# The second attention's projection as three fp32r products of halves, in place of one fp32 product

### Which function is being tuned?

```python
def _L1_xattn_ref(x, y, y_mask, W, b):
    x_proj = relu(einsum('bxd,ed->bxe', x, W) + b)      # the product that the change touches
    y_proj = relu(einsum('byd,ed->bye', y, W) + b)
    scores = einsum('bxd,byd->bxy', x_proj, y_proj)
    scores = where(y_mask[:, None, :], -inf, scores)
    return einsum('bxy,byd->bxd', softmax(scores), y)

x = x + tanh(g_xattn[0]) * _L0_xattn_ref(_layernorm(x), ctx, ...)
x = x + tanh(g_ffn[0]) * _L0_ffn_ref(_layernorm(x), ...)        # experts, two per row
x = x + tanh(g_xattn[1]) * _L1_xattn_ref(_layernorm(x), ctx, mask, W, b)
x = x + tanh(g_ffn[1]) * _L1_ffn_ref(_layernorm(x), ...)        # MLP with ternary weights
```

### What was edited?

Halves for the projection, and tables that share places.

The weight of the second attention is split once, in `b_last_pass` on VectorE, into a high half and a low half (fp32r). The transposed rows of each group are copied out of PSUM as a high half by ScalarE, and VectorE then subtracts that from PSUM to get the low half (`c_low`). The projection becomes the sum of three fp32r products: high weight with high rows, low weight with high rows, high weight with low rows. TensorE waits for the low halves of the rows, and before group 0 also for those of the weight. Small tables of the routing are put in places of others, and three go to another region, to make room; the ring keeps its six buffers. In stage d `c_low(n + 1)` stands on VectorE behind the low half of hidden product `at`, ahead of the routing steps of that product.

```diff
@@ -162,6 +162,7 @@
+        w1l = place("weights", "context_weight_low", [P, KC, D], F32R)
...
+        xcT_l = place("weights", "x_norm_c_T_low", [P, KC, GN], F32R, at=cursor["weights"] - KC * GN * 4)
+        w1c = place("weights", "context_weight_high_made", [P, KC, D], F32R, at=cursor["weights"] - KC * GN * 4)
+        cursor["weights"] += KC * D * 4
...
-        qi = place("weights", "slot_tile_and_chunk", [P, 2, JT, 2], I32)
...
+        qi = place("weights", "slot_tile_and_chunk", [P, 2, JT, 2], I32, at=rk_at)
...
-        eq = place("weights", "is_slot", [P, JT, E])
...
+        eq = place("weights", "is_slot", [P, JT, E], at=rpex_at)
...
@@ -285,11 +303,13 @@
 
         xnc = place("work", "x_norm_c", [P, G, D], at=xdh_at)
         xpT = place("work", "x_projected_T", [P, KC, GN], at=xdh_at)
-        xcT = place("work", "x_norm_c_T", [P, KC, GN], at=xdl_at)
+        xcT_h = place("work", "x_norm_c_T_high", [P, KC, GN], F32R, at=xdl_at)
         scT = place("work", "scores_c_T", [L, GN], at=xdl_at)
         PT = place("work", "probs_c_T", [L, GN], at=ud_at)
         EC = place("work", "probs_c", [P, G, L])
+        w1t_at = cursor["work"]
         w1t = place("work", "context_weight", [P, KC, D])
+        w1h = place("work", "context_weight_high", [P, KC, D], F32R, at=w1t_at)
         ypT = place("work", "context_projected_T", [P, KC, BL])
         mcol = place("work", "mask_bias", [L, B])
 
@@ -382,7 +402,9 @@
         yb_r = sem("context_projected_copied")
         tpc = sem("x_transposed_c_in_psum")
         xnc_r = sem("x_normalised_c_ready")
-        xTc_r = sem("x_transposed_c_saved")
+        xTc_r = sem("x_transposed_c_high_saved")
+        xTl_r = sem("x_transposed_c_low_saved")
+        w1_r = sem("context_weight_halves_ready")
         xupc = sem("x_updated_c")
         stats_c = sem("ln_stats_c_ready")
         inv_c = sem("ln_rstd_c_ready")
@@ -912,11 +934,14 @@
                     transpose_pair(xnc, pair, tpc)
 
             def c_project(c):
-                pe.wait_ge(xTc_r, 2 * c + 2)
+                pe.wait_ge(xTl_r, 2 * c + 2)
+                if c == 0:
+                    pe.wait_ge(w1_r, 2)
                 for m in range(KC):
                     for k in range(KC):
-                        last = mm(ps[:, 2 + m, :], w1t[:, k, m * P:(m + 1) * P], xcT[:, k, :],
-                                  start=(k == 0), stop=(k == KC - 1))
+                        for i, (w, t) in enumerate(((w1h, xcT_h), (w1l, xcT_h), (w1h, xcT_l))):
+                            last = mm(ps[:, 2 + m, :], w[:, k, m * P:(m + 1) * P], t[:, k, :],
+                                      start=(k == 0 and i == 0), stop=(k == KC - 1 and i == 2))
                     last.then_inc(xp_ps, 1)
 
             def c_scores_T(c, b):
@@ -1375,7 +1400,7 @@
             def c_turn(c):
                 for pair in range(2):
                     act.wait_ge(tpc, 1 + pair + 2 * c)
-                    act.activation(xcT[:, :, 2 * pair * P:(2 * pair + 2) * P],
+                    act.activation(xcT_h[:, :, 2 * pair * P:(2 * pair + 2) * P],
                                    ps[:, pair, :].rearrange("p (k c) -> p k c", k=KC), ACT.Copy).then_inc(xTc_r, 1)
 
             def c_project(c):
@@ -1895,6 +1920,20 @@
                 for j in range(G):
                     normalise(G * c + j, xnc[:, j, :], xnc_r)
 
+            def c_low(c):
+                for pair in range(2):
+                    dve.wait_ge(xTc_r, 2 * c + pair + 1)
+                    t = slice(2 * pair * P, (2 * pair + 2) * P)
+                    dve.tensor_tensor(xcT_l[:, :, t], ps[:, pair, :].rearrange("p (k c) -> p k c", k=KC),
+                                      xcT_h[:, :, t].bitcast(F32), ALU.subtract).then_inc(xTl_r, 1)
+
+            def halve_context_weight():
+                st.link(dve.tensor_copy(w1c[:], w1t[:]))
+                dve.tensor_tensor(w1l[:], w1t[:], w1c[:].bitcast(F32), ALU.subtract).then_inc(w1_r, 1)
+                dve.wait_ge(w1_r, 1)
+                dve.tensor_copy(w1h[:], w1c[:].bitcast(F32)).then_inc(w1_r, 1)
+                dve.wait_ge(w1_r, 2)
+
             def c_max(c):
                 dve.wait_ge(sb_ps, c + 1)
                 dve.tensor_reduce(nmc[:], ps[:, 3, 0:G * L].rearrange("p (j c) -> p j c", j=G), X, ALU.max,
@@ -1951,6 +1990,8 @@
                     b_add(g, s, m)
                     if m == 0:
                         c_norm(0)
+                        halve_context_weight()
+                        c_low(0)
                     if m == 1:
                         a_measure(B - 1, (6, 7))
                     if m == 2:
@@ -2134,6 +2175,8 @@
                         for c in range(HC):
                             low(c, full, part, rest, 3 * HC * n + HC * (layer + 1) + c + 1)
                             t = HC * layer + c
+                            if b is not None and t == at:
+                                c_low(n + 1)
                             if s is not None and t == 0:
                                 r_mask(s)
                             if s is not None and t == 1:
```

More of the change, by code:

```diff
@@ L171, in program @@
         xsl = place("weights", "slot_rows_T_low", [P, 2, KC, 2 * P], F32R)
+        xcT_l = place("weights", "x_norm_c_T_low", [P, KC, GN], F32R, at=cursor["weights"] - KC * GN * 4)
+        w1c = place("weights", "context_weight_high_made", [P, KC, D], F32R, at=cursor["weights"] - KC * GN * 4)
+        cursor["weights"] += KC * D * 4
         wrb = place("weights", "router_of_batch", [P, KC, E])
         rlg = place("weights", "batch_logits", [P, JT, 2 * E])
+        rtop_at = cursor["weights"]
         rtop = place("weights", "batch_top8", [P, JT, E])
         rwant = place("weights", "batch_to_mark", [P, JT, E])
+        rmarked_at = cursor["weights"]
         rmarked = place("weights", "batch_marked", [P, JT, 2 * E])
         rlsub = place("weights", "batch_logits_less_max", [P, JT, E])
+        rpex_at = cursor["weights"]
         rpex = place("weights", "batch_exp", [P, JT, E])
@@ L186, in program @@
         cf = place("weights", "batch_weight", [P, JT, E])
+        rk_at = cursor["weights"]
         rk = place("weights", "rank", [P, JT + 1, E])
@@ L191, in program @@
         vi = place("weights", "slot_number_integer", [P, JT, 2], I32)
-        qi = place("weights", "slot_tile_and_chunk", [P, 2, JT, 2], I32)
-        qf = place("weights", "slot_tile_and_chunk_value", [P, 2, JT, 2])
-        row4 = place("weights", "slot_row", [P, JT, 2])
-        eq = place("weights", "is_slot", [P, JT, E])
+        kept = cursor["weights"]
+        qi = place("weights", "slot_tile_and_chunk", [P, 2, JT, 2], I32, at=rk_at)
+        cursor["weights"] = kept
+        kept = cursor["weights"]
+        qf = place("weights", "slot_tile_and_chunk_value", [P, 2, JT, 2], at=rk_at + 2 * JT * 2 * 4)
+        cursor["weights"] = kept
+        kept = cursor["weights"]
+        row4 = place("weights", "slot_row", [P, JT, 2], at=rtop_at)
+        cursor["weights"] = kept
+        kept = cursor["weights"]
+        eq = place("weights", "is_slot", [P, JT, E], at=rpex_at)
+        cursor["weights"] = kept
         ti = place("weights", "count_integer", [P, E], I32)
@@ L202, in program @@
         sbase = place("weights", "slot_base", [P, E])
[L203 to L206, removed]
+        kept = cursor["weights"]
+        e24 = place("weights", "tile_past_expert", [1, EB, E], at=rmarked_at)
+        cursor["weights"] = kept
+        esum = place("small", "tile_experts_past", [1, EB])
+        iota = place("small", "tile_numbers", [1, EB])
+        eid = place("small", "tile_expert_column", [1, NSB, EB], I32)
         tri = place("weights", "triangle", [P, P])
```

### What did one profiled run look like?

One profiled execution on the slowest core, in us unless ns is written; L12 is line 12 of the kernel. 1 busy time (PEld: TensorE's weight loads), 2 busy tenths in 40 slices (PEclk: granted clock), 3 DMA queues, 4 the chain that ended last, 5 costly groups with the idle time before them and its releaser, 6 DMA issues.

```text
span 1066.3 us, 14394 instructions
## 1 busy us (share of the span) xinstructions
PE 1019.4 (96%) x5218; PEld 828.4 (78%) x5218; DVE 506.3 (47%) x1391; ACT 478.4 (45%) x877; POOL 305.4 (29%) x432
## 2 busy tenths in 40 slices
PE   7989998997999999999999999999999999999996
PEld 4757776766789987887889877878898788788885
DVE  6567766765633362456333625563246345134311
ACT  1345442554545353445544544455445444534431
POOL 0025453321251244223502442235034322112111
PEclk9989999998999999999999999999999999999998
DMA  9930003631376365443664654337546545344440
GB/s 336 376 112 2 1 1 119 200 119 40 110 243 206 131 214 158 127 126 113 227 212 138 198 158 137 121 114 233 201 151 197 160 125 158 102 136 153 144 138 23
DMA packets 44276, 158.93 MB, mean 149 GB/s; under 512 B 6448, under 2 KB 6832, under 8 KB 43306
## 3 DMA queue, kind: packets, MB, share of 16 engines
q0 software_dynamic: 29952, 104.88, 31.8%
q1 hardware_dynamic: 10826, 40.63, 11.1%
q10 hardware_dynamic: 3424, 12.45, 3.0%
HBM read 138.01 MB, written 29.36 MB: 157 GB/s over the span
## 4 chain that ended last, share of the span: by engine, by line
PE 83%; DVE 7%; ACT 5%; issue 2%; POOL 1%; DMA 0%; DVEq 0%; POOLq 0%; ACTq 0%
PE psum L1022 55%; PE psum L918 3%; PE psum L822 2%; PE psum L1094 2%; PE psum L1096 2%; PE psum L1095 2%; PE psum L1070 1%; PE psum L832 1%; PE psum L704 1%; PE psum L680 1%; PE psum L944 1%; PE psum L926 1%; PE psum L718 1%; PE psum L734 1%; PE psum L1048 1%
## 5 line engine op out<-in xcount | busy, mean ns | idle before, releaser
L2249 POOL DMA_DIRECT2D mlp_pieces<-in_mlp x176 | 96.5, 556 | 432.9 <-PE psum L1022 429.4
L1022 PE MATMUL psum<-hidden_a_high,mlp_pieces 128*128 128x512 f32 x512 | 205.7, 402 | 0.0
L1022 PE MATMUL psum<-hidden_b_high,mlp_pieces 128*128 128x512 f32 x512 | 202.9, 396 | 0.0
L1022 PE MATMUL psum<-hidden_b_low,mlp_pieces 128*128 128x512 f32 x512 | 199.6, 390 | 0.0
L1022 PE MATMUL psum<-hidden_a_low,mlp_pieces 128*128 128x512 f32 x512 | 199.6, 390 | 0.0
L2095 DVE TENSOR_TENSOR hidden_a_low<-hidden_a,hidden_a_high 128x512 fp32r<-128x512 f32 x128 | 88.2, 689 | 174.0 <-ACT hidden_a_high L1484 173.1
L2095 DVE TENSOR_TENSOR hidden_b_low<-hidden_b,hidden_b_high 128x512 fp32r<-128x512 f32 x64 | 44.4, 693 | 169.4 <-ACT hidden_b_high L1484 169.4
L1022 PEld LDWEIGHTS psum<-hidden_a_high,mlp_pieces 128*128 128x128 f32 x512 | 96.1, 188 | 23.5 <-issue 2.8
L1501 ACT ACTIVATE hidden_a<-psum,mlp_scales 128x512 f32<-128x512 f32 x64 | 44.1, 689 | 154.4 <-PE psum L1022 154.4
L1022 PEld LDWEIGHTS psum<-hidden_a_low,mlp_pieces 128*128 128x128 f32 x512 | 96.2, 188 | 21.7 <-issue 2.6
L1022 PEld LDWEIGHTS psum<-hidden_b_high,mlp_pieces 128*128 128x128 f32 x512 | 96.2, 188 | 20.2 <-issue 0.8
(11 more groups left out here) (290 smaller groups left out, 1825.4 us busy)
## 6 DMA issues: line engine op xcount, KB each, us to landing
mlp_pieces<-in_mlp POOLq DMA_DIRECT2D x176, 512.0 KB, 4.0
slots<-in_zeros SPq DMA_DIRECT2D x3, 3072.0 KB, 37.0
yrows<-expert_rows ACTq DMA_DIRECT2D x18, 512.0 KB, 3.1
mlp_piece_to_examine<-in_mlp SPq DMA_DIRECT2D x16, 512.0 KB, 4.4
slot_rows<-slots SPq DMA_DIRECT2D x15, 512.0 KB, 4.6
x_residual<-in_x SPq DMA_DIRECT2D x4, 1024.0 KB, 23.4
out<-x_residual SPq DMA_DIRECT2D x8, 512.0 KB, 3.4
expert_in<-in_Wi SPq DMA_DIRECT2D x1, 2048.0 KB, 15.6
```

The lines of the kernel that those rows point to most:

```text
L1022: last = mm(o, a, b, start=(k == 0 and i == 0), stop=(k == n_k - 1 and i == len(parts) - 1))
L2249: pool.dma_start(mlp_ring[:, r % RING, :], d["mlp"][r % NCHECK]).then_inc(ring_in[r % RING], 16)
```

### How fast was the old version?

| | |
|---|---|
| median of three runs | 1067.27 us (1067.16 to 1069.19) |
| profiled execution, its own time | 1068.09 us |
| span of its trace | 1066.3 us |
| TensorE matmul (PE) busy | 1019.4 us, 96% of the span |
| VectorE (DVE) busy | 506.3 us, 47% |
| ScalarE (ACT) busy | 478.4 us, 45% |
| GpSimd (POOL) busy | 305.4 us, 29% |
| chain that ended last, by engine | PE 83%, DVE 7%, ACT 5%, issue 2% |
| chain, line 918 (the projection) | 3% of the span |
| granted TensorE clock, mean | 0.986 |

### What happened to the run time?

Run time stayed within half a per cent, down by 0.33%.

The changed kernel takes 1064.37 us (median of 8 runs, 1062.99 to 1066.39), the kernel before 1067.58 us in 8 runs beside it (1067.08 to 1069.34). The ratio is 0.9967, 95% interval 0.9956 to 0.9979: faster by about 3.5 us (2.2 to 4.7; the medians differ by 3.2). The profiled execution took 1063.24 us.

The account below looks back on a forecast made before the run. The prediction took TensorE to bound the kernel where the change acts, the chain of waits running through the projection itself. Its terms, -4.9 + 0.9 = -4.0 us, gave 1063.3 us, range 1060.8 to 1067.0.

Parts of the forecast that it names:

- A projection gives back 0.70 us: Second attention's projection: twelve fp32r matmuls at 0.228 us take 2.73 us instead of 3.43; seven in stage d give 4.9 us.
- The subtractions are hidden in the MLP stage, with 1.5 us to spare: Stage d, group 4: low halves done near 704.8 us, projection starts at 706.29, so seven subtractions should stay off the path.
- The routing steps come 1.4 us later, and the MLP hides that: Stage d, VectorE: routing steps behind the two subtractions come about 1.4 us later, taken as hidden by the MLP group's rest.
- The expert pass loses 0.9 us, once: Before group 0's projection: halves not hidden, TensorE waits about 1.6 us and gets 0.7 back, a loss of 0.9 us.
- the price of VectorE's copies: Expert pass: two copies and a subtraction of 128x512, at up to 0.69 us each, last until about 216.7 us.
- The strongest way to the other side: Stage d: VectorE falls behind, all seven projections wait 1.4 us; +5.8 us in all, about 1073 us; chance of slower 0.11.
- -4.9 and +0.9: Forecast sum: -4.9 us from seven shorter projections in stage d, +0.9 us lost once in the expert pass; together -4.0 us.

### Why was the prediction right, and where its terms were off?

The change makes the second attention's projection twelve fp32r matmuls instead of four fp32 products. The main cause of the gain is that the projection lies whole on TensorE's path and became 0.63 us shorter, from 3.43 to 2.80 us in the chain of waits, seven times in the MLP stage: 7 x 0.63 = 4.4 us, and the stretch of that stage which holds the seven is 4.46 us shorter, at a granted clock of 1.00 before and after. Put back alone, with the halves, the waits and the new places kept, the fp32 product took the whole gain with it: 1068.09 us, ratio to the kernel before 1.0009 (0.9994 to 1.0023). With one of the three products left out, so that a projection holds the chain for 1.86 us, the kernel took 1056.32 us.

Point by point:

- **A projection gives back 0.70 us.** Right in kind, a little high. The prediction priced a matmul at 0.228 us, from sixteen MLP matmuls in 3.64 us. In the projection twelve take 2.80 us, 0.233 each, so the gain is 0.63 us each and 4.4 us in the MLP stage instead of 4.9. Why these are 2% slower than those of the MLP was not tried.
- The Trainium skill, page "FP8 and Floating Point Precision", section "TensorE Precision Notes", says that true fp32 takes four passes through the array. By that alone, with one pass for each fp32r product, three passes for four would be an estimate of 3/4 of 3.43 us, 2.57 us; the trace shows 2.80 us, a ratio of 0.82, and the measurement decides.
- **The subtractions are hidden in the MLP stage, with 1.5 us to spare.** Right. In group 4 they end 1.7 us before TensorE comes to the projection. With the low halves of the rows left out, the stretch that would hold fourteen of them took 783.07 us against 783.25 with them, in one trace of each.
- **The routing steps come 1.4 us later, and the MLP hides that.** Right, but with little left over. GpSimd's scatter of the rows to their slots starts 1.2 us later in group 0, and without the subtractions it starts as early as before. There the routed rows landed 1.6 us before TensorE loaded them in the kernel before, and 0.3 us before with the change; in group 2 TensorE's weight loads wait 0.28 us for them. With one of the three products left out TensorE waited 1.2 us in group 0; but in that trace the load of those rows was also issued 1.6 us later behind the scatter than in the changed kernel's, and why was not tried.
- **The expert pass loses 0.9 us, once.** The mechanism was right, both of its sizes were not. TensorE was forecast to wait 1.6 us before the projection of group 0, and waited 0.81. The step that failed is the price of VectorE's copies: they were bounded by the subtraction's 0.69 us and took 0.42 and 0.43 us, so the weight's halves were done 1.53 us after the normalisation instead of 2.1. And the projection was to give 0.7 us back, but gave 0.37: it held the chain for 3.06 us there, against 2.80 in the same place when the low halves of the rows were left out and TensorE did not wait. So the loss at the end of that projection was 0.44 us. From the normalisation to the first MLP matmul the pass took 31.92 us against 31.82, only 0.10 more, as the trace of the kernel before has a VectorE pause of 0.46 us further on that the changed kernel's has not (0.34 us on the path); nothing shows that the change removes it.
- The Trainium skill, page "VectorE: DVE Perf Modes", section "The perf-mode tier table (the rule you actually need)", gives a copy of fp32 within SBUF a mode twice as fast, and an fp32 operation on two tensors none. The rows agree in kind: 0.42 us for the copy of 128x512, 0.69 us for the subtraction, a ratio of 1.6.
- **The strongest way to the other side**, VectorE falling behind so that the projection waits in every group, did not come: the only wait for low halves of the rows is that of group 0.

That the sum came so close is in part luck. The terms were -4.9 and +0.9; the traces show -4.4 and +0.4, and -0.3 from the pause, which the prediction did not have. That is -4.3 us from the normalisation to the end, against -4.0 forecast. The ratio of the runs says -3.5 us (-4.7 to -2.2), and the median of 1064.37 us lies 1.1 us over the forecast of 1063.3 and inside its range.

### What carries over to other kernels?

On a path bound by TensorE, price a change of number format by the chain of waits, per product and at the shape of the product: one fp32 product of 128x128 by 128x512 held the chain for 0.86 us (3.43 / 4) and three fp32r products for 0.70 us (2.80 / 4). The gain is only had if the engine that makes the low halves has spare time right there; read that from the timeline, as the time between the end of the copies and the first matmul that needs them. In the MLP stage that time was there; in the expert pass it was not, and the shorter projection of group 0 was no gain. Then look one step further at what stands behind the new work on that engine: here the routing moved by 1.2 us, and its spare time in group 0 fell from 1.6 to 0.3 us.

### What did the runs show of the hardware?

The same stretch of work differed by over 1 us between kernels because of TensorE's clock. Between the expert pass and the MLP TensorE has nothing to run for 4 us, and the MLP begins at 0.50 of the full clock, 1.2 GHz. The stretch without work and the 5 us behind it, of the changed kernel and then of the one without the low halves of the rows (columns: stretch, its length, busy time and instructions of TensorE's matmuls, its weight loads, VectorE, ScalarE and GpSimd, granted TensorE clock, share of the DMA engines, GB/s):

```profile
241.85:245.85 4.00, 0.00 (x0) 0.00 (x1) 3.09 (x11) 2.38 (x4) 1.21 (x2) 0.86 0.00 0
245.85:250.85 5.00, 5.00 (x12) 3.93 (x13) 0.46 (x1) 0.69 (x1) 0.00 (x0) 0.50 0.00 0
```

```profile
241.91:245.91 4.00, 0.00 (x0) 0.00 (x0) 3.09 (x11) 2.38 (x4) 1.21 (x2) 0.93 0.00 0
245.91:250.91 5.00, 5.00 (x16) 3.90 (x16) 0.81 (x2) 0.69 (x1) 0.00 (x0) 0.72 0.00 0
```

In the one the clock stays at 0.50 through the 5 us, in the other it is back at full within them (0.72 on average), and TensorE starts sixteen matmuls there instead of twelve. The stretch from the first MLP matmul to the transposes for group 1 takes 32.30 us in the one and 31.02 us in the other. A difference of 1 us between two single executions of this kernel is therefore no evidence on a change; the stretches behind the stall, at a clock of 1.00, agree to 0.2 us (783.25 and 783.07).

The Trainium skill, page "TensorE: Matmul & The Clock Gate", section "What's actually happening", says that the engine has two clocks, 1.2 GHz at rest and 2.4 GHz when busy, and that activity releases the higher one. The rows above agree, with 0.50 after the 4 us without matmuls and 1.00 in the stretch behind the transposes for group 1.

A projection that TensorE has had to wait for holds the chain 0.26 to 0.28 us longer than one that follows other matmuls. In group 0, behind a wait, the twelve fp32r matmuls took 3.06 us against 2.80 in the MLP stage; with the fp32 product put back it was 3.70 against 3.43, and with eight fp32r matmuls 2.14 against 1.86. Without the wait, in the same place, twelve took 2.80.
